# Recurrent layers: front interleaved by chunk, mixing weights split a layer ahead, last gate in group four, key FFN input-outer

**Profile.** The page is one execution under the profiler, slowest core; times in us unless marked ns, Lnnn a source line. Parts: engine busy times, 40 slices in busy tenths (PEclk is TensorE's granted clock), DMA queues, the critical chain, the costliest instruction groups (busy, mean ns, idle before and its releaser), DMA issues. The chain is left out here.

```text
span 4465.5 us, 65182 instructions
## 1 busy us (share of the span) xinstructions
PE 3814.7 (85%) x23616; PEld 2362.2 (53%) x23616; DVE 2705.7 (61%) x5791; ACT 2295.1 (51%) x4528; POOL 1808.3 (40%) x1913
## 2 busy tenths in 40 slices
PE   7888889788888888979888889897988889989797
PEld 4454655545544455545554446554555454655455
DVE  5765546565577555666566755566656676456665
ACT  5675634434667563443465756343446575534343
POOL 4544542332464444232245444423224544442322
PEclk9999989899999998989999999898999999989898
DMA  3032210102213221010221322101022133110102
GB/s 129 24 107 66 77 57 30 56 20 93 73 37 92 69 83 47 30 56 20 95 75 38 88 75 77 47 30 56 20 96 74 39 87 85 67 47 30 56 30 94
DMA packets 94554, 276.01 MB, mean 62 GB/s; under 512 B 25472, under 2 KB 25984, under 8 KB 73088
## 3 DMA queue, kind: packets, MB, share of 16 engines
q1 hardware_dynamic: 94208, 271.58, 18.7%
HBM read 201.24 MB, written 4.19 MB: 46 GB/s over the span
## 5 line engine op out<-in xcount | busy, mean ns | idle before, releaser
L793 POOL TENSOR_SCALAR probs<-probs,row_inv 128x512 f32<-128x512 f32 x1024 | 692.9, 693 | 642.0 <-DVE row_inv L708 642.0
L652 ACT ACTIVATE probs<-probs,row_max 128x512 f32<-128x512 f32 x1024 | 733.7, 726 | 131.4 <-DVE row_max L724 130.5
L547 PE MATMUL ps<-ident,probs 128*128 128x128 f32 x4096 | 606.0, 289 | 180.4 <-ACT pT L646 154.3
L547 PEld LDWEIGHTS ps<-ident,probs 128*128 128x128 f32 x4096 | 476.4, 146 | 389.8 <-ACT pT L646 218.6
L357 PE MATMUL ps<-mix,wring 128*128 128x512 f32 x1024 | 491.1, 625 | 4.7 <-DMA wring<-in_blocks_dram 4.7
L646 ACT ACTIVATE pT<-ps 128x512 f32<-128x512 f32 x768 | 431.0, 603 | 114.6 <-PE ps L547 114.0
L522 PE MATMUL ps<-kstack,qstack 96*128 96x512 f32 (+1 forms) x1024 | 375.9, 462 | 15.5 <-DVE row_max L724 6.4
L724 DVE CUSTOM_DVE_ANT_0 probs<-ps,maskA 128x512 f32<-128x512 f32 x512 | 329.3, 681 | 44.0 <-PE ps L522 44.0
L724 DVE CUSTOM_DVE_ANT_0 probs<-ps,neg 128x512 f32<-128x512 f32 x512 | 340.6, 685 | 8.9
L357 PEld LDWEIGHTS ps<-mix,wring 128*128 128x128 f32 x1024 | 199.6, 200 | 230.9 <-issue 211.8
L322 POOL TENSOR_TENSOR ffn_w<-wring,ffn_w 128x2048 fp32r<-128x2048 f32 x32 | 146.5, 4577 | 362.6 <-ACT ffn_w L317 362.6
(11 more groups left out here) (175 smaller groups left out, 7396.0 us busy)
## 6 DMA issues: line engine op xcount, KB each, us to landing
wring<-in_blocks_dram SPq DMA_DIRECT2D x151, 1024.0 KB, 5.1
qstack<-hi SPq DMA_DIRECT2D x256, 64.0 KB, 2.0
kstack<-hi SPq DMA_DIRECT2D x256, 64.0 KB, 2.0
maskA<-in_mask_dram SPq DMA_DIRECT2D x9, 1024.0 KB, 7.3
rows<-in_rows_dram SPq DMA_DIRECT2D x8, 1024.0 KB, 4.6
qstack<-hi SPq DMA_DIRECT2D x256, 32.0 KB, 2.0
qstack<-lo SPq DMA_DIRECT2D x128, 64.0 KB, 2.0
kstack<-lo SPq DMA_DIRECT2D x128, 64.0 KB, 2.0
```

The costliest lines, as they stand in the source:

```text
L547: ins = nc.tensor.transpose(tile[:, qc * P:(qc + 1) * P], probs[:, m % PSLOTS, qc, kc * P:(kc + 1) * P], ident[:, :])
L652: nc.scalar.activation(p, p, ACT.Exp, bias=row_max[:, n % PSLOTS, qc:qc + 1], scale=-1.0, accum_out=row_sum[:, n % PSLOTS, qc:qc + 1]).the ...
L793: nc.gpsimd.tensor_scalar(p, p, row_inv[:, (n - 1) % PSLOTS, qc:qc + 1], 1.0, ALU.mult, ALU.mult)\
```

**Starting point.**

- time, median of 3: 4464.34 us (4461.33 to 4470.94)
- profiled execution: 4467.31 us, span 4465.5 us
- mean granted TensorE clock: 0.935
- TensorE busy: 3814.7 us, 85%
- VectorE busy: 2705.7 us, 61%
- ScalarE busy: 2295.1 us, 51%
- GpSimd busy: 1808.3 us, 40%

**Task.**

```python
xa = ln(x); sx = previous(xa) - xa
xxx = tanh((xa + sx * maa_x) @ maa_w1).reshape(b, l, 5, 32)      # five mixers
xxx = einsum('blfd,fde->blfe', xxx, maa_w2)                      # mixing weights
xk, xw, xv, xr, xg = (xa + sx * (maa_stack[j] + xxx[j]) for j in range(5))
w = exp(-exp(time_decay + tanh(xw @ td_w1) @ td_w2))
r, k, v = xr @ Wr.T, xk @ Wk.T, xv @ Wv.T                        # 32 heads of 16
g = silu(xg @ Wg.T)
out_t = r_t . (u * k_t v_t + s);  s = k_t v_t + w_t * s          # scan over the tokens
og = groupnorm(out) * gn_w + gn_b
x1 = x + (og * g) @ Wo.T
xc = ln(x1); sx2 = previous(xc) - xc
rr = sigmoid((xc + sx2 * ffn_r) @ Wfr.T)
kk = square(relu((xc + sx2 * ffn_k) @ Wfk.T))
x = x1 + rr * (kk @ Wfv.T)
```

**Change tried.**

1. The mixing weights get one buffer pair per layer. Layer 2's are loaded and split during the MLP (low part on GpSimd), layer 3's during layer 2's FFN (low part on VectorE).
2. The front's order on TensorE is w, k, r, v, g in place of k, w, v, r, g, with other matmuls put between the mixing matmuls chunk by chunk. The decay's first product is summed from an xa part and a mixed part (four matmuls more). The first r projection now comes before the first v projection, both after the decay matmuls. On ScalarE the two exponentials of the decay alternate; on GpSimd the additions for g follow group 0's products.
3. The last gate (`gate(3)` with its silu) moves from after `wo(1)` into group four, ahead of the root. `wo(0)` is cut in two with `tokens_to_y` between, and `variance` comes before `wo(1)`.
4. The low parts of the output and key weights are made by VectorE, no longer by GpSimd; ScalarE makes the output weights' high part earlier in group four.
5. The key projection of the FFN runs over input chunks in the outer loop with four open PSUM banks; the value weights' high part is made before the relus.

```diff
-            for name in 'kw':
-                for c in range(C):
-                    mixing(name, c)
-            project(0, 'k')
+            for fc in range(C):
+                mixer(0, fc)
+            decay_in(0, False)
+            decay_in(1, False)
+            pe.wait_ge(*(pool_done if l == 2 else dve_done).when('mix_w', l))
+            for c in range(3):
+                mixing('w', c)
+            decay_in(2, False)
+            mixing('w', 3)
+            decay_in(3, False)
+            for c in range(C):
+                mixing('k', c)
+                decay_in(c, True)
+            for c in range(C):
+                mixing('r', c)
+                mixer(1, c)
             for c in range(C):
                 mixing('v', c)
-            tile = take(pe, 'td', l)
-            for fc in range(C):
-                mix_wait(pe, l, 'w', fc)
-                m = nc.tensor.matmul(tile[0:64, :], small[:, SMALL_TD1 + fc * 64:SMALL_TD1 + (fc + 1) * 64],
-                                     mix[:, MIX_AT['w'], fc, :], start=(fc == 0), stop=(fc == C - 1))
-            m.then_inc(*tile_ready.reach('td', l))
-            for c in range(C):
-                mixing('r', c)
+                project(0, 'k', (c,))
             pe.wait_ge(*act_emptied.when('td', l))
             for c in range(C):
...
                                  start=True, stop=True).then_inc(*tile_ready.reach('decay', l, c))
-            project(0, 'v')
-            project(0, 'r')
             for c in range(C):
                 mixing('g', c)
+                project(0, 'r', (c,))
+            project(0, 'v')
...
                 middle(hg, 1)
+                if hg == C - 1:
+                    gate(C - 1)
...
-            wo(0)
+            wo(0, (0, 1))
             tokens_to_y(C - 1)
+            wo(0, (2, 3))
+            variance(C - 1)
             wo(1)
-            variance(C - 1)
-            gate(C - 1)
             roots_to_features(C - 1)
...
-            for c in range(C):
-                to_T3(pe, take(pe, 'fk', l, c), f'fk_{l}', (act_hi[:, 0], act_lo[:, 1]), c, tile_ready.reach('fk', l, c),
-                      ready=(lambda fc: pe.wait_ge(*dve_done.when('xk2_lo', l, fc))) if c == 0 else None)
+            for fc in range(C):
+                pe.wait_ge(*dve_done.when('xk2_lo', l, fc))
+                for c in range(C):
+                    for k, (w, x_) in enumerate(three(w_parts(f'fk_{l}'), (act_hi[:, 0], act_lo[:, 1]))):
+                        m = nc.tensor.matmul(ps[:, c, :], w[:, fc * H + c * P:fc * H + (c + 1) * P], x_[:, fc, :],
+                                             start=(fc == 0 and k == 0), stop=(fc == C - 1 and k == 2), skip_group_check=True)
...
+        def dve_w(dve, name):
+            dve.wait_ge(*act_done.when('whi', name))
+            high, low = w_parts(name)
+            nc.vector.tensor_tensor(low, weights(name), high.bitcast(F32), ALU.subtract).then_inc(*dve_done.reach('wlo', name))
...
@@ VectorE, in group hg
+                if hg == C - 1:
+                    dve_w(dve, f'o_{l}')
                 bonus(hg, 4)
                 states(hg)
                 spread(hg, 0)
...
             gated(C - 1)
             low_part('gated', C - 1, 2)
+            dve_w(dve, f'fk_{l}')
...
@@ ScalarE, in group hg
+                if hg == C - 1:
+                    act_w(act, f'o_{l}')
                 middle(hg, 0)
...
                 middle(hg, 1)
                 if hg == C - 1:
-                    act_w(act, f'o_{l}')
+                    gate_in(C - 1)
                 spread(hg, 0)
...
-            gate_in(C - 1)
             act.wait_ge(*dve_emptied.when('var', l, C - 1))
             nc.scalar.activation(hroot[:, :, :], hvar[:, :, :], ACT.Sqrt).then_inc(*act_done.reach('root', l, C - 1))
...
             act_w(act, f'fr_{l}')
+            if l == 2:
+                act_mixers(act, 3)
...
+            act_w(act, f'fv_{l}')
             for c in range(C):
                 act.wait_ge(*tile_ready.when('fk', l, c))
...
@@ GpSimd
             pool_norm(pool, f'a{l}', 1e-5)
             previous(f'a{l}', 1)
-            pool.wait_ge(*pool_done.when('sx', f'a{l}', 3))
-            pool.wait_ge(*act_done.when('mix_w', l))
-            nc.gpsimd.tensor_tensor(mix_w[64:96, :], mixers[64:96, :], mix_w[64:96, :].bitcast(F32), ALU.subtract)\
-                .then_inc(*pool_done.reach('mix_w', l))
...
-            pool_w(pool, f'o_{l}')
-            pool_w(pool, f'fk_{l}')
```

More of the change, by code:

```diff
@@ L170, in build @@
     assert over <= low_act
[L171 to L174, removed]
+    z, over = place('z', [32, 2, L], low_act)
     state_bd, over = place('state_bd', [P, NB // 2, P], low_act)
@@ L178, in build @@
     assert over <= low_act + 8 * C * L
+    mixers3, _ = place('mixers3', [96, 5 * H], at)
     w2, at = place('w2', [P, C, L // 2], at)
@@ L183, in build @@
     vT, at = place('vT', [P, 2, L], at)
+    mix_w3, over = place('mix_w3', [96, 5 * H], at, F32R)
     v_blocks, at = place('v_blocks', [P, C, 4, 2, 4, HS], at)
     k_tok, at = place('k_tok', [P, C, P], at)
-    yT, at = place('yT', [P, L], at)
-    sqT, at = place('sqT', [P, L], at)
-    rstd_j, at = place('rstd_j', [P, C, HEADS, HS], at)
+    assert over <= at
     hvar, at = place('hvar', [P, C, HEADS], at)
@@ L195, in build @@
     smean, at = place('smean', [P, C], at)
+    mixers2, _ = place('mixers2', [96, 5 * H], low_z - 12 * C * L)
+    mix_w2, over = place('mix_w2', [96, 5 * H], at, F32R)
+    yT, at = place('yT', [P, L], at)
+    sqT, at = place('sqT', [P, L], at)
+    rstd_j, at = place('rstd_j', [P, C, HEADS, HS], at)
     gT, at = place('gT', [P, C, L], at)
+    assert over <= at
+    MIXERS, MIX_W = {2: mixers2, 3: mixers3}, {2: mix_w2, 3: mix_w3}
     low_mask = 4 * (2 * C * H + WSLOTS * C * H)
@@ L298, in used, with low_made @@
             return tile_ready.when(*LAST[name])
+        def low_made(name):
+            return (dve_done if name[:2] in ('o_', 'fk') else pool_done).when('wlo', name)
         def freed(name):
-            return pool_done.when('wlo', name) if name in SPLIT else used(name)
+            return low_made(name) if name in SPLIT else used(name)
         def w_parts(name):
@@ L825, in pe_rwkv, with mixer, decay_in @@
             small = weights(f'small_{l}')
-            for part, (n0, rows_) in enumerate(((0, 128), (128, 32))):
-                tile = ps[:, part, :]
-                for fc in range(C):
[L829 to L834, removed]
+            FIRST = {'k': 3, 'r': OBANK, 'v': 2}
+            def mixer(part, fc):
+                n0, rows_ = ((0, 128), (128, 32))[part]
+                pe.wait_ge(*dve_done.when('xin', l, fc))
+                m = nc.tensor.matmul(ps[0:rows_, part, :], small[:, SMALL_MAA + fc * 160 + n0:SMALL_MAA + fc * 160 + n0 + rows_],
+                                     mix[:, 1, fc, :], start=(fc == 0), stop=(fc == C - 1))
+                if fc == C - 1:
+                    m.then_inc(*tile_ready.reach('z', l, part))
+            def decay_in(fc, mixed):
+                src = mix[:, MIX_AT['w'], fc, :] if mixed else xa[:, fc, 1:L + 1]
+                if mixed:
+                    pe.wait_ge(*dve_emptied.when('mix', l, 'w', fc))
+                m = nc.tensor.matmul(ps[0:64, 2, :], small[:, SMALL_TD1 + fc * 64:SMALL_TD1 + (fc + 1) * 64], src,
+                                     start=(fc == 0 and not mixed), stop=(fc == C - 1 and mixed))
+                if fc == C - 1 and mixed:
+                    m.then_inc(*tile_ready.reach('td', l))
             def mixing(name, c):
@@ L839, in mixing, with project @@
                     pe.wait_ge(*dve_done.when('z_lo', l, name))
-                    pe.wait_ge(*(act_emptied.when('z', l, int(f == 4)) if name in 'rg' else act_done.when('z_hi2', l, name)))
+                    pe.wait_ge(*(act_emptied.when('z', l, int(f == 4)) if name in 'vg' else act_done.when('z_hi2', l, name)))
                 tile = take(pe, 'mix', l, name, c)
-                nc.tensor.matmul(tile, mix_w[0:96, f * H + c * P:f * H + (c + 1) * P], zstack[0:96, f, :],
+                nc.tensor.matmul(tile, MIX_W[l][0:96, f * H + c * P:f * H + (c + 1) * P], zstack[0:96, f, :],
                                  start=True, stop=True).then_inc(*tile_ready.reach('mix', l, name, c))
-            def project(hg, name, fcs=range(C), tile=None):
-                if hg == 0:
+            def project(hg, name, fcs=range(C)):
+                if hg == 0 and 0 in fcs:
                     w_wait(pe, f'{name}_{l}')
-                tile = take(pe, f'{name}p', l, hg) if tile is None else tile
+                tile = take(pe, f'{name}p', l, hg) if hg > 0 else ps[:, FIRST[name], :]
                 to_T(pe, tile, weights(f'{name}_{l}'), mix[:, MIX_AT[name]], hg, fcs=fcs,
@@ L851, in project @@
                      ready=(lambda fc: mix_wait(pe, l, name, fc)) if hg == 0 else None)
-                return tile
-            for name in 'kw':
-                for c in range(C):
```

(134 more changed lines are left out.)

6 lines of the change are left out of this document (4 added, 2 removed).

**After the run.** Change in run time: -2.3%.

The changed kernel took 4362.93 us (median of 4, 4359.02 to 4371.74); the kernel before, timed beside it, 4467.59 us. The ratio is 0.977, 95% interval [0.975, 0.979]: 105 us, or about 13 us in each of the eight layer passes.

The account below looks back on a forecast made before the run. TensorE was taken to set the pace in the recurrent layers, waiting at times for short chains on other engines. Front 6, tail 6.5 and key FFN zero gave 12.5 us per pass, times 8 is 100 us: 4364 us, range 4325 to 4410.

Parts of the forecast that it names:

- 6 in the front: Front of each layer pass: early split and interleaved order, less the r weights' load, save about 6 us.
- 6.5 in the tail: Tail: 3.6 us for gate, 0.6 silu, 2.5 product, some 2 shorter waits, less 2 for residual adds: about 6.5 saved.
- the split: Front: splitting mixing weights a layer ahead removes about 5 us of VectorE waiting in the second recurrent layer, 2.5 in the first.
- the order: Front: interleaving chunks fills some 6 us of TensorE gaps, but a 4.68 us load then precedes the receptance projection.
- The table load: Tail, chain to the root: the table switch may remain there after the last gate leaves; no size given.
- Zero was forecast: Key FFN: some 2 us of waits removed, offset by tiles ending together, the 1.90 us value split and later sigmoids.
- the late sigmoids: Key FFN: sigmoids start later and hold up the fourth receptance tile; 2.8 us in the slower case.
- The other side: Load 4.68, both VectorE splits 5.6, late sigmoids 2.8 land on path: 13 us against 12 gained, 4472 us; slower 0.05.
- VectorE's splits: Output and key weights: about 2.8 us each on VectorE; first falls into idle time, second delays residual adds by about 2.

**Why the prediction was right, and which of its steps were off.**

A pass is one recurrent layer for one sample: its front, four head groups, its tail with the output projection, and its FFN; there are eight. The two recurrent layers are called layer 2 and layer 3.

**The total.** 4364 us were forecast and 4362.93 measured, but this rests on errors that cancelled, and so on luck. 12.5 us were forecast for every pass: 6 in the front, 6.5 in the tail, none elsewhere. In the traces the five stages sum to 16.3 us saved in layer 2's passes and 8.1 in layer 3's: 9.3 and 7.4 in the front, 8.2 and 6.1 in group four and tail, less 1.9 and 2.2 in the FFN, and less 3.2 in layer 3's middle groups (head groups one to three). The forecast's own terms also give less than its 6 us for the front: 2.5 or 5 for the split and 1.3 for the order are 3.8 us in layer 2 and 6.3 in layer 3, 5.1 in the mean, which would have made 4371 us.

**The main cause: TensorE no longer waits for two chains, one held up by GpSimd in the front, one by the last gate in the tail.** With GpSimd's split of the mixing weights put back into layer 3's front alone, the kernel took 4389.45 us, and that front 74.78 us where it had taken 67.68. With the last gate put back behind the variance it took 4403.37 us, the tail 40.7 us where it had taken 32.7. By ratio to the kernel before, 0.9831 and 0.9863 against 0.977, these are some 27 us for four passes and some 41 us for eight, out of about 103. The third large part is the early split in layer 2's four fronts, 8.2 us in each.

**Front, the early split.** The prediction priced the wait beside GpSimd's split at 5 us in layer 3 and half of that in layer 2. The mechanism held. With the front's old order of work and the early split, layer 3's front took 69.74 us against 75.07 before: 5.3 us, close to the forecast; with the new order the split is worth 7.1. The size that was wrong is layer 2's: there the early split, together with small weights that no longer load behind the mixers (TensorE had waited 3.9 to 4.4 us for them), is worth 8.2 us (69.88 us with the old order of work, 78.12 before), against the forecast 2.5. With the split back, a VectorE subtraction of two SBUF operands started beside it took 6.06 us in place of 0.69. The Trainium skill, *SBUF — State Buffer*, section "Who interferes with whom", describes the pair of ports that VectorE and GpSimd share as an exclusive lock, for which a VectorE instruction with two SBUF inputs contends with a GpSimd instruction that reads SBUF; the trace agrees, as the subtraction ended 0.55 us behind GpSimd's 5.84 us.

**Front, the interleaved order.** The prediction had it fill gaps worth 6 us and put the 4.68 us load of the r weights in front of the r projection, 1.3 us net. Measured against the old order with the same early splits, the front is 1.1 and 2.1 us shorter, so the net was right, but both terms were too small. The load is there: 4.36 us of idle TensorE. What was missed is that the clock falls with it: after 4 us with 0.40 us of work TensorE had a granted clock of 0.50, the 1.2 GHz level, and the next projection matmuls took 2.07 and 1.45 us for 0.86. With the r weights loaded before the v weights and nothing else changed, the kernel took 4310.75 us and the fronts fell by 6.4 and 6.1 us; they were then 7.5 and 8.1 us shorter than with the old order.

**What the order won was lost elsewhere.** With the old order and the early splits the kernel took 4356.59 us, ratio 0.9761, inside the interval of the change. The prediction had no term for this: layer 3's middle groups, whose matmuls are those of before, took 3.2 us more. In three of its four passes TensorE stops there for 1.8 to 2.2 us in the middle of 128 small matmuls, with nothing shown that it waits for, and the clock falls behind it (mean 0.95 to 0.97 for 1.00); the fourth pass has no stop and takes 58.90 us, as before. With the old order the stop stands in none of layer 3's passes. What makes TensorE stop, and why the order of work moves it, stays open. The middle groups were not left wholly alone: GpSimd's decays and first entries for the later groups now come behind the first group's products. Layer 3's group four also took 34.88 us with the new order and 32.86 with the old, by a wait that is told with the tail.

**Tail.** 6.5 us were forecast; group four (the last head group) and tail together gave 8.2 and 6.1. The gate's place, with the order of the output product and the variance around it, is about 5 us of it. The low parts on VectorE are about 2: with them back on GpSimd the kernel took 4386.36 us and the tail 2.3 and 2.0 us more, and VectorE's gated product 3.72 us in place of 0.75. The table load did stay in front of the root (1.28 us), as forecast. Not seen was that the earlier high part of the output weights waits 1.96 us for its load while ScalarE owes TensorE the square of the previous group's output; TensorE idles for it in five of the eight passes, from 0.6 to 2.2 us; those passes take 33.3 to 36.3 us for group four, the other three 32.80. With the r weights loaded before the v weights, all eight take 32.80.

**Key FFN.** Zero was forecast, and the FFN took 1.9 and 2.2 us more. The term that was mis-sized is the late sigmoids. They hold the fourth receptance tile up by 3.06 us, where the waits that the input-outer order takes away were 0.89 and 1.03 us, and the stretch behind the wait has a granted clock of 0.58. With the old form the kernel took 4349.37 us, ratio 0.9747 with an interval that overlaps the change's, and the FFN fell from 49.78 to 47.67 us in layer 3, all that it had lost, but in layer 2 only from 50.35 to 49.59. The rest of layer 2's loss was not traced; its FFN also carries the split of layer 3's mixing weights now. Whether it is the loop order or the value split ahead of the squares was not tried apart.

**The other side.** Of the costs that were to make it slower, the load (4.36 us) and the late sigmoids (3.06 us) did land on the path. VectorE's splits took 2.28 us each, not 2.8, and cost less than the time beside GpSimd that they save.

**What to carry to other kernels.**

When matmuls are reordered, reorder the weight loads with them: here a projection put directly behind the last user of its slot paid 4.36 us of the load, and then ran matmuls at half clock. A long GpSimd operation on SBUF operands can cost VectorE nearly its own length where VectorE's two-operand work meets it (5.4 us for 5.84), so place it where VectorE is idle, or let VectorE do it in 2.28 us for 4.54. Freed time is only kept if the engine that evacuates the banks keeps its order of urgency: here the late sigmoids cost more than the new loop order won. And a total that comes out is no proof of its terms: here two stages gave more and two gave less than was forecast.

**What was unexpected of the hardware.**

A wait of 4.36 us of TensorE was worth 6.2 us: the rest is the matmuls behind it at a granted clock of 0.50. And a stretch of the same matmuls can go from 58.6 to about 62 us, by one stop of TensorE of 1.8 us that the profile shows no wait for and one dip of the clock to 0.57 behind it. Idle time of that size does not always bring the dip: in one pass a stop of 1.57 us passed at 1.00 (60.48 us for the stretch), and in the kernel before, 4 us of group one with TensorE busy for 1.87 us, and the 4 us after them, passed at 1.00.
